# A Mamba layer and a mixture of experts in one launch: scaling the off-chunk product in PSUM, and adding the skip product to the diagonal one

## The diff under test

The off-chunk product in bank 6 is multiplied by the decays in place. The second pass adds the skip product `xD` to the diagonal product of bank 5 and writes `y`. The third adds `y` to bank 6, in place. The fourth multiplies bank 6 by the gate and writes `y`. The waits of VectorE on `xD`, and on the readers of the old `y`, stand at the second pass. On TensorE, the products of a chunk wait for all four passes of the chunk before (two, until now), and the second half of the segment sums, in bank 6, waits for four passes where the first half waits for two.

```diff
--- before.py
+++ after.py
@@ -627,7 +627,7 @@
 
                     wait(pe, q_m, 2 * min(c + 2, NC))
                     wait(pe, q_xdt, c + 1)
-                    wait(pe, q_yv, 4 * (c - 1) + 2)
+                    wait(pe, q_yv, 4 * (c - 1) + 4)
                     for h in range(NH):
                         for lo in range(0, P, HD):
                             pe.matmul(bank[5][lo:lo + HD, h * HD:(h + 1) * HD], em[p][:, h, lo:lo + HD], xdt[p][:, h, :],
@@ -644,9 +644,9 @@
 
 
                     wait(pe, q_ub, 2 * c + 2)
-                    wait(pe, q_yv, 4 * (c - 2) + 2)
                     wait(pe, q_m, 2 * c)
                     for n in range(2):
+                        wait(pe, q_yv, 4 * (c - 2) + 2 + 2 * n)
                         for part in range(2):
                             mm = pe.matmul(bank[5 + n][:, :], mask_gt,
                                            ub[part][:, 4 * n:4 * n + 4, :].rearrange("p h l -> p (h l)"),
@@ -1018,10 +1018,8 @@
                 if on(c):
 
                     wait(dve, q_y, c + 1)
-                    wait(dve, q_yt, c - 1)
-                    wait(dve, q_sq, c - 1)
-                    dve.tensor_tensor(y[p], bank[6][:, :].rearrange("p (h d) -> p h d", h=NH), heads(e_all, c),
-                                      ALU.mult).then_inc(q_yv, 1)
+                    off_chunk = bank[6][:, :].rearrange("p (h d) -> p h d", h=NH)
+                    dve.tensor_tensor(off_chunk, off_chunk, heads(e_all, c), ALU.mult).then_inc(q_yv, 1)
                 if on(r):
 
                     wait(dve, q_op, r + 1)
@@ -1032,8 +1030,10 @@
                     dve.scalar_tensor_tensor(out=u_res[p], in0=bank[3][:, 0:D], scalar=rms[:, p:p + 1], in1=u_res[p],
                                              op0=ALU.mult, op1=ALU.add).then_inc(q_r, 1)
                 if on(c):
-                    wait(dve, q_yv, 4 * c + 1)
-                    dve.tensor_tensor(y[p], bank[5][:, :].rearrange("p (h d) -> p h d", h=NH), y[p],
+                    wait(dve, q_xd, c + 1)
+                    wait(dve, q_yt, c - 1)
+                    wait(dve, q_sq, c - 1)
+                    dve.tensor_tensor(y[p], bank[5][:, :].rearrange("p (h d) -> p h d", h=NH), xD[p],
                                       ALU.add).then_inc(q_yv, 1)
                 if on(r):
 
@@ -1041,16 +1041,14 @@
                     dve.bn_stats(bst[p], u_res[p]).then_inc(q_r, 1)
                 if on(c):
                     wait(dve, q_yv, 4 * c + 2)
-                    wait(dve, q_xd, c + 1)
-                    dve.tensor_tensor(y[p], y[p], xD[p], ALU.add).then_inc(q_yv, 1)
+                    dve.tensor_tensor(off_chunk, off_chunk, y[p], ALU.add).then_inc(q_yv, 1)
                 if on(r):
                     wait(dve, q_r, 4 * r + 3)
                     dve.bn_aggr(mv[:, r, :], bst[p]).then_inc(q_r, 1)
                 if on(c):
                     wait(dve, q_yv, 4 * c + 3)
                     wait(dve, q_silz, c + 1)
-                    dve.tensor_tensor(y[p].rearrange("p h d -> p (h d)"), y[p].rearrange("p h d -> p (h d)"), zs[p],
-                                      ALU.mult).then_inc(q_yv, 1)
+                    dve.tensor_tensor(y[p].rearrange("p h d -> p (h d)"), bank[6][:, :], zs[p], ALU.mult).then_inc(q_yv, 1)
 
                     wait(dve, q_st, c + 1)
                     wait(dve, q_sd, c + 1)
```

## The program it belongs to

```python
zxbcdt = u @ in_proj_w                       # z, xBC and dt
xBC = silu(causal_conv(xBC, 4 taps) + conv_bias)      # x, B and C
Y_diag = einsum('bcln,bcsn,bhcls,bcshp->bclhp', C, B, Lmat, x * dt)
Y_off = einsum('bcln,bchpn,bhcl->bclhp', C, states, exp(A_cs))
y = Y_diag + Y_off + D_param * x
y = y * (z * sigmoid(z))
y = y * rsqrt(mean(y ** 2) + EPS) * norm_weight
x = layernorm(u + y @ out_proj_w)
idx = argmax(softmax(x @ Wr))                # one expert a token
x = layernorm(x + p_max * (gelu(x @ W1[idx] + b1[idx]) @ W2[idx] + b2[idx]))
```

## The kernel as it stood

| what | value |
|---|---|
| time, median of 3 runs | 760.5 us (760.46 to 760.76) |
| the profiled execution's own time | 761.61 us |
| its span | 759.8 us |
| TensorE busy over the span | 690.8 us (91%) |
| VectorE, ScalarE, GpSimd busy | 520.9, 431.3, 429.1 us |
| stretch 240.2 to 285.5 us, four steady steps: TensorE busy | 45.30 of 45.30 us |
| the same stretch: VectorE busy | 43.55 us |
| the same stretch: granted TensorE clock | 1.00 |
| stretch 376.0 to 421.0 us, the last steps: TensorE busy | 37.66 of 45.00 us |
| chain that ended last: TensorE, VectorE | 80%, 5% |

### One profiled run, no edit

The page is one execution under the profiler, slowest core; times in us unless marked ns, Lnnn a source line. Parts: engine busy times, 40 slices in busy tenths (PEclk is TensorE's granted clock), DMA queues, the critical chain, the costliest instruction groups (busy, mean ns, idle before and its releaser), DMA issues.

```text
span 759.8 us, 14803 instructions
## 1 busy us (share of the span) xinstructions
PE 690.8 (91%) x4946; PEld 569.8 (75%) x4946; DVE 520.9 (69%) x1397; ACT 431.3 (57%) x996; POOL 429.1 (56%) x504
## 2 busy tenths in 40 slices
PE   6788999999999999999998146999999999999993
PEld 4565777777777777777765036999999999999993
DVE  2769999999999999999995592444444444444442
ACT  2577888888888888888883102333343343333430
POOL 0056787788778778778784053344454444444422
PEclk9899999999999999999998556999999999999997
DMA  8563010010014000020004601010111101101100
GB/s 270 189 221 119 1 29 29 15 29 28 15 30 139 15 30 28 16 84 29 18 26 143 247 1 42 28 42 29 39 35 33 42 30 42 43 28 37 33 6 0
DMA packets 30667, 42.96 MB, mean 57 GB/s; under 512 B 4637, under 2 KB 25761, under 8 KB 30466
## 3 DMA queue, kind: packets, MB, share of 16 engines
q1 hardware_dynamic: 23186, 27.46, 10.9%
q0 software_dynamic: 3744, 9.31, 4.0%
q10 hardware_dynamic: 3664, 5.24, 2.1%
HBM read 33.61 MB, written 9.31 MB: 56 GB/s over the span
## 4 chain that ended last, share of the span: by engine, by line
PE 80%; DVE 5%; issue 2%; DMA 2%; POOL 1%; ACT 0%; POOLq 0%; DVEq 0%
PE bank L742 19%; PE bank L754 18%; PE bank L555 10%; PE bank L620 7%; PE bank L672 6%; PE bank L633 4%; PE bank L636 4%; PE bank L651 3%; PE bank L699 3%; PE bank L660 2%; PE bank L689 2%; PE bank L731 1%; DMA arena<-in_L_attn_u 1%; PE bank L666 1%; DVE one_pass L1142 1%
## 5 line engine op out<-in xcount | busy, mean ns | idle before, releaser
L990 DVE SCALAR_TENSOR_TENSOR arena<-bank,arena 128x128 f32<-128x128 f32 x576 | 154.4, 342 | 15.1 <-ACT arena L807 14.9
L742 PE MATMUL bank<-arena 128*128 128x128 f32 x1248 | 148.4, 277 | 0.3 <-issue 0.3
L742 PEld LDWEIGHTS bank<-arena 128*128 128x128 f32 x1248 | 145.1, 195 | 0.7 <-issue 0.6
L754 PE MATMUL bank<-arena 128*128 x624 | 141.0, 379 | 0.0
L444 POOL TENSOR_TENSOR one_pass<-arena 128x1024 fp32r<-128x1024 f32 x64 | 120.1, 1898 | 36.5 <-ACT arena L792 36.5
L915 ACT ACTIVATE arena<-bank,arena 128x128 f32<-128x128 f32 x312 | 89.2, 369 | 85.2 <-PE bank L742 85.2
L754 PEld LDWEIGHTS bank<-arena 128*128 128x128 f32 x624 | 115.6, 190 | 14.1
L555 PEld LDWEIGHTS bank<-arena 128*128 128x128 f32 x768 | 94.5, 195 | 18.2 <-issue 14.9
L555 PE MATMUL bank<-arena 128*128 128x131 f32 x768 | 95.3, 281 | 3.2 <-DVE arena L990 3.2
L1187 DVE TENSOR_TENSOR arena<-bank,arena 128x256 f32<-128x256 f32 x39 | 16.6, 425 | 117.3 <-PE bank L754 117.3
L503 POOL TENSOR_SCALAR arena<-arena 128x1 f32<-128x1 f32 x39 | 8.9, 229 | 137.8 <-DVE arena L1196 137.8
(11 more groups left out here) (171 smaller groups left out, 1172.2 us busy)
## 6 DMA issues: line engine op xcount, KB each, us to landing
arena<-in_L_ffn_W SPq DMA_DIRECT2D x11, 1024.0 KB, 5.7
arena<-in_L_ffn_W ACTq DMA_DIRECT2D x5, 1024.0 KB, 8.8
arena<-in_L_attn_u SPq DMA_DIRECT2D x16, 256.0 KB, 5.7
arena<-in_L_attn_u SPq DMA_DIRECT2D x32, 128.0 KB, 2.1
x_rows<-arena SPq DMA_DIRECT2D x32, 128.0 KB, 1.7
arena<-in_L_attn_in_proj_w SPq DMA_DIRECT2D x1, 1280.0 KB, 9.7
arena<-in_L_ffn_b SPq DMA_DIRECT2D x1, 1024.0 KB, 4.7
arena<-x_rows,arena POOLq DMA_INDIRECT x39, 3.3
```

Of the source, the lines that this page charges most:

```text
L742: mm = pe.matmul(bank[(1, 6)[p] + m // 4][:, (m % 4) * P:(m % 4 + 1) * P], w1_cur[p][:, k, m * P:(m + 1) * P], xgT[p][:, k, :], start=(k = ...
L754: mm = pe.matmul(bank[3 + p][:, 0:D], hT[p][:, k, :], w2_sb[:, bass.ds(e, 1), k, :] .rearrange("p o d -> p (o d)"), start=(k == 0), stop=( ...
L990: dve.scalar_tensor_tensor(out=cv[p][:, m, :], in0=conv_in(m, k, P), scalar=cw_sb[:, m, k:k + 1], in1=cv[p][:, m, :], op0=ALU.mult, op1=AL ...
```

## Expected

TensorE was taken to bound the steady steps, which keep their length; 760.5 us plus 1.55 for the last chunk's wait gives 762.05, plus 0.05 for a slower write into the bank 762.1 us, range 760.7 to 763.4.

## Timing with the edit

The edit hardly moved the run time (+0.32%).

| what | before | after |
|---|---|---|
| time, median of 8 runs each | 760.71 us | 763.34 us (762.68 to 765.18) |
| ratio after to before | | 1.0032, 95% interval 1.0022 to 1.0043 |
| the profiled execution's own time, and its span | 761.61, 759.8 us | 765.18, 763.4 us |
| four steady steps, 240.2 to 285.5 us: TensorE, VectorE, GpSimd busy | 45.30, 43.55, 35.76 us | 45.30, 43.55, 34.16 us |

The kernel became slower by 2.4 us (0.0032 x 760.7), with 1.7 and 3.3 us as the ends of the interval; the two medians lie 2.6 us apart. The profiled execution is the slowest of the eight after, so its own gap of 3.6 us shows more than the median does.

The account below looks back on a forecast made before the run.

Parts of the forecast that it names:

- a slower write: Passes writing into a bank: 0.05 us added at the end of the sum, giving 762.1 us.
- the later release of bank 6: Steady steps: bank 6 is held until 247.92 us, needed about 0.6 us after 248.15; hidden, step length unchanged.
- The step that failed: Last steps: the last chunk's products start 1.55 us later, and the whole 1.55 us reaches the end, 762.05 us.
- The rival of the prediction: Last load of residual rows: set by traffic, its 6.47 us shrink by 1.5, time 760.6 us; within 0.2% given 0.44.

## Looking back

### Why the direction was right and the size too small

**The main cause.** The change makes TensorE's products of the last chunk wait for the gate product of the chunk before, because that gate product now reads bank 6. In the short last steps nothing hides this wait: TensorE stands idle for 1.76 us and the products start 1.65 us late. This one wait, put alone into the kernel before, made it slower by the ratio 1.0035 (1.0021 to 1.0050); the whole change made it 1.0032 (1.0022 to 1.0043). The changed kernel with these two products in free banks, so that they wait for no pass, took 0.9999 (0.9986 to 1.0011) of the time before.

**The passes in PSUM cost nothing that shows.** The prediction priced a pass over 512 columns alike with and without a bank, 0.68 to 0.69 us, and then added 0.05 us for a slower write, for which it had no row. The in-place passes took 0.70 and 0.68, beside 0.69 and 0.68 before. With all of them in place and the wait gone, the time before came back, within some 1.1 us.

**The steady steps kept their length.** The prediction said that the later release of bank 6 is hidden there, since the segment sums need that bank only at their second half. They started at 248.31 us with bank 6 released at 248.08, and four steps kept TensorE busy 45.30 of 45.30 us in both kernels. In step 32 the second half did wait, 0.86 us, which the prediction had not seen. It cost nothing: the next transposes waited for VectorE's state update in any case, at 395.96 us before and 396.07 after, when the whole trace after runs 0.11 us later.

**The step that failed: only the wait reaches the end.** The prediction's sum was "760.5 + 1.55 = 762.05", with 0.05 for a slower write. It had the wait right within 0.1 us, but took everything behind it as moved along at the old length. The 0.1 us is the step from the end of the gate product to the first product, put at 0.05 us and measured as 0.15 (405.70 to 405.85 us). Measured were 2.4 us in all. Two terms were missing:

- The clock. In the profiled execution the granted clock fell from 1.00 to 0.50 after the idle time, and the off-chunk and output products took 4.57 us instead of 2.88: 1.69 us more. It does not happen each time; with the wait alone the profiled execution had the same 1.76 us of idle time and a clock of 1.00. With three useless products in the idle time the changed kernel took 1.0019 (1.0009 to 1.0028) of the time before instead of 1.0032. The kernel with the wait alone took 1.0020 (1.0010 to 1.0029) filled and 1.0035 (1.0021 to 1.0050) unfilled. So filling seems to save about 1 us, and that it is the clock that is saved is likely, not proved: the intervals overlap, the filled kernels were timed on another occasion than the unfilled ones, and the clock of the timed executions in this stretch is not recorded. Nor does the clock fall only behind this wait. In the profiled executions of both filled kernels it stayed up there, but had fallen to 0.50 one step earlier, in step 32, after idle times that the unfilled kernels have as well, and cost 1.55 and 1.58 us. So each kernel, the one before included, carries such a chance elsewhere, and the timed ratios hold it too. The Trainium skill, "TensorE: Matmul & The Clock Gate", section "What's actually happening", says that the gate looks at activity on a schedule that does not start with the kernel, so that the same kernel differs from run to run. The two profiles with equal idle time and unequal clocks agree with that.
- A gain of 0.41 us. GpSimd's short operation after the norm statistics lies on the chain. It took 0.63 us before and 0.22 after, since the gate product beside it no longer reads two operands in SBUF.

By the profiled execution the sum is 1.65 + 1.69 - 0.41 = 2.93 us, and the store of the chain is issued 2.94 us late. Where the clock holds it is 1.24 us, and filled it measured 1.4 us (0.0019 x 761). The timed 2.4 us lie between the sums with and without the fall; how often the clock falls there is not shown.

**The rival of the prediction** was that the last load of residual rows is set by traffic and swallows the delay. It did not: the load took 6.47 us before and 6.83 after. The expert loads beside it moved along, as the prediction said: the first of that group was issued at 413.39 us before and at 416.44 after. The load varies by itself, from 5.83 to 7.97 us over the profiled executions of all kernels. So does the stretch behind it, up to the second expert block, from 46.80 to 49.75 us. This variation blurs differences of a microsecond. One run stays open: with the diagonal product free to start at once and only the product into bank 6 held for the gate product, TensorE idled 0.50 us and the store was 0.14 us late, but the time was 1.0017 (1.0005 to 1.0029) of before. In its profiled execution the last load and the wait for gathered rows at the second expert block took the difference; what the other executions lost is not shown.

**The range** of 760.7 to 763.4 us held the 763.34 us, at its very edge. No term of the prediction's sum reaches so far up: that the time fell inside is in part luck, since neither the clock nor GpSimd's gain was in it.

### What to carry to other kernels

A buffer that is held longer is priced at the place where the pipeline is shortest, its first and last steps, not in the steady step: here some thirty steps hid the wait and one did not. A wait of TensorE costs its own length plus what the clock may take afterwards, so the sum needs a second term, with a spread. Where a last step has free banks, putting its products there takes such a wait away; here that brought the time to 0.9999 (0.9986 to 1.0011) of before. And one profiled execution is one draw: before a clock fall is put down to an edit, look for falls in steps that the edit does not touch.

### What the runs showed of the hardware

- A VectorE pass over 128x512 float32 that reads and writes the same bank takes 0.70 and 0.68 us, as one that stays in SBUF does (0.68 us).
- GpSimd's operation on one column took 0.63 us and ended 0.09 us after VectorE's, while VectorE multiplied two SBUF operands. It took 0.22 us once one of these operands was in a bank, and 0.22 us in the kernel before in the last two steps, where VectorE multiplied nothing beside it. The Trainium skill, "SBUF — State Buffer", section "Who interferes with whom", says that a VectorE instruction with two SBUF inputs contends with a GpSimd instruction that reads SBUF, and that one with at most one such input, outside its two-port modes, does not. The trace agrees, and shows the waiting as busy time of GpSimd: some 0.41 us in each of 30 chunks, most of the 13.4 us by which GpSimd is less busy.
- After 1.76 us of idle time of TensorE in step 33 the granted clock fell to 0.50 in one profiled execution and stayed at 1.00 in another. After 0.50, 0.33 and 0.32 us in that step it stayed at 1.00 in all three profiles.
- Short idle times did not protect it one step earlier: in two of eight profiled executions it fell to 0.50 in step 32, after idle times of 0.68 and 0.87 us in one and 0.64 and 1.09 us in the other. The other six had idle times as long there and kept 1.00.
